# Another order of the steps of an expert tile, with rings for row numbers and scales, in a one-core decoder layer

**Profiler page.** How to read it: one execution, slowest core, us unless ns; L and a number is a source line. 1 busy time by engine, 2 the same in 40 slices (tenths; PEclk the granted TensorE clock), 3 DMA queues, 4 the chain that set the end, 5 groups by cost and what they waited for, 6 DMA issues and landing times.

```text
span 1081.1 us, 17493 instructions
## 1 busy us (share of the span) xinstructions
PE 950.8 (88%) x5345; PEld 719.1 (67%) x5345; DVE 687.3 (64%) x1389; ACT 498.0 (46%) x1691; POOL 562.8 (52%) x533
## 2 busy tenths in 40 slices
PE   5999699999998979998988998997879699789976
PEld 3757567677766757676756765765666577578765
DVE  1255666666678787778787769778436766244431
ACT  1212255555554545554554554554544634244440
POOL 1111545555566667766685668576458554133330
PEclk8978899999998999998998999999989899899998
DMA  9996166465523523432442363342113122033327
GB/s 284 243 243 180 41 194 210 142 220 159 158 79 103 149 87 98 145 102 84 120 132 84 103 175 104 96 124 54 30 52 98 34 62 67 0 91 92 93 81 233
DMA packets 79354, 130.97 MB, mean 121 GB/s; under 512 B 10624, under 2 KB 47936, under 8 KB 79264
## 3 DMA queue, kind: packets, MB, share of 16 engines
q1 hardware_dynamic: 62800, 82.76, 28.1%
q0 software_dynamic: 16464, 47.10, 13.9%
HBM read 71.98 MB, written 41.06 MB: 105 GB/s over the span
## 4 chain that ended last, share of the span: by engine, by line
PE 51%; POOL 16%; DVE 13%; issue 12%; ACT 4%; DMA 3%; SPq 0%; DVEq 0%; POOLq 0%; ACTq 0%
PE ps L1410 47%; POOL qa L639 5%; POOL p L644 3%; PE ps L1528 2%; DVE qt L852 2%; DVE nmax L858 2%; ACT p L1259 2%; DMA qs<-qt 2%; PE ps L1801 1%; DVE qa L849 1%; DVE ps L1092 1%; POOL hs L689 1%; PE ps L1825 1%; DVE oTl L870 1%; POOL e2b L665 1%
## 5 line engine op out<-in xcount | busy, mean ns | idle before, releaser
L644 POOL TENSOR_TENSOR p<-p,pinv 128x512 f32<-128x512 f32 x128 | 133.0, 1039 | 205.2 <-DVE pinv L865 204.7
L1259 ACT ACTIVATE p<-ps,nmax 128x128 f32<-128x128 f32 x512 | 180.8, 367 | 115.2 <-DVE nmax L858 113.0
L639 POOL TENSOR_TENSOR qa<-qa,qs 128x512 f32<-128x512 f32 x128 | 163.2, 1275 | 48.6 <-DMA qs<-qt 48.4
L1410 PEld LDWEIGHTS ps<-ka,qa 128*128 128x128 f32 x1024 | 139.7, 198 | 3.7
L1410 PE MATMUL ps<-ka,qa 128*128 128x128 f32 x1024 | 138.5, 279 | 0.0
L1273 ACT ACTIVATE oTh<-ps 128x256 fp32r<-128x256 f32 x128 | 49.1, 384 | 187.1 <-PE ps L1410 187.1
L1410 PE MATMUL ps<-qn1h,mw 128*128 128x512 f32 x256 | 115.2, 450 | 11.4 <-DVE mw L772 6.9
L849 DVE TENSOR_TENSOR qa<-ps,rope 128x512 f32<-128x512 f32 x128 | 87.1, 681 | 50.8 <-PE ps L1410 50.3
L1410 PE MATMUL ps<-pT,ckv 128*64 128x256 f32 x512 | 85.6, 413 | 30.4 <-ACT pT L1266 30.2
L1259 ACT ACTIVATION_READ_ACCUMULATOR p<-ps,nmax 128x1 f32 x512 | 105.0, 205 | 0.0
L1410 PE MATMUL ps<-oTh,wo 128*128 128x512 f32 x256 | 99.2, 428 | 1.7 <-DVE oTl L870 0.9
(11 more groups left out here) (230 smaller groups left out, 1972.4 us busy)
## 6 DMA issues: line engine op xcount, KB each, us to landing
mw<-mws POOLq DMA_DIRECT2D x24, 1024.0 KB, 5.6
hs<-hrow SPq DMA_DIRECT2D x64, 258.0 KB, 8.7
qs<-qt SPq DMA_DIRECT2D x256, 64.0 KB
wo<-wos POOLq DMA_DIRECT2D x24, 512.0 KB, 4.1
mws<-mw SPq DMA_DIRECT2D x8, 1024.0 KB, 8.1
raw_m<-in_head SPq DMA_DIRECT2D x8, 896.0 KB, 6.2
raw_v<-in_head SPq DMA_DIRECT2D x8, 640.0 KB, 6.0
rows<-hs SPq DMA_DIRECT2D x39, 129.0 KB, 2.1
```

The lines of the kernel that those rows point to most:

```text
L639: pool.tensor_tensor(query, query, qs[:, job % 2, :], ALU.subtract).then_inc(q_set, 1)
L644: pool.tensor_tensor(p[:, n % 3, :, :], p[:, n % 3, :, :], pinv[:, n % 3, :].unsqueeze(2).to_broadcast([128, HG, S]), ALU.mult).then_inc(s ...
L1259: last = act.activation(p[:, n % 3, hd, :], bank(S_BANK + n % 2)[:, hd * S:hd * S + S], ACT.Exp, bias=nmax[:, n % 2, hd:hd + 1], accum_out ...
L1410: return pe.matmul(out, lhsT, rhs, start=start, stop=stop, **kw)
```

**Starting point.**

| what | value |
|---|---|
| median of 3 runs | 1081.14 us (1081.01 to 1082.44) |
| the profiled execution, its span | 1082.88 us, 1081.1 us |
| granted TensorE clock, mean | 0.938 |
| first rT, last yrow | 935.60 us, 1050.7 us |
| TensorE idle ahead of the last shared down product, released by GpSimd's actl | 0.77 us |
| "issue" in the chain ahead of the first gate/up product | 0.68 us |
| TensorE idle by "issue" from 940 to 1055 us | 7.7 us, 4 times |
| ScalarE on a tile: hTh, gated, ah, yrow | 385, 317, 377, 473 ns |
| VectorE on a tile: row_at, hTl, acts, al | 159, 417, 338, 424 ns |

**Reference program.**

```python
router_logits = x @ Wr
probs = jax.nn.softmax(router_logits, axis=-1)
routing_weights, selected = jax.lax.top_k(probs, 2)          # of E = 8 experts
C = jnp.einsum('tk,tke->te', routing_weights, jax.nn.one_hot(selected, E))
expert_out = jax.vmap(lambda wg, wu, wd: silu(x @ wg) * (x @ wu) @ wd)(Wg, Wu, Wd)   # F = 176
moe_out = jnp.einsum('te,eth->th', C, expert_out)
shared = sigmoid(x @ Wsg) * (silu(x @ Sg) * (x @ Su) @ Sd)                            # FS = 704
out = x + moe_out + shared
```

**Change tried.** The four steps of a turn are done in the order of a tile's path (rT of i, gu of i-1, aT of i-2, dn of i-3), on TensorE, ScalarE and VectorE alike. Row numbers get a ring of 8 of their own, and scales are copied into one, so a row buffer is free when hTl of its tile is made, and not when its result has been scattered. Experts' numbers of the first 16 tiles are loaded ahead of the last two shared down products, and each later load is done one load ahead. Within a product, the low part of the left operand now comes second.

```diff
+AHEAD = 2
+META = 8
-        row_at = sb(after, "row_at", [128, RING], I32)
+        row_at = sb(after, "row_at", [128, META], I32)
+        row_w = sb(after, "row_w", [128, META])
 # SyncE
-                now(sp, y_out[i % RING], 16 * (i // RING))
+                now(sp, hTl_set, i - RING + 1)
                 sp.dma_start(rows[:, i % RING, :], ...
 # VectorE: now hTl (i), acts (i-1), al (i-2); before al, acts, hTl
+                if i < NT:
+                    dve.wait_ge(hTh_set, i + 1)
+                    dve.tensor_tensor(row_at[:, i % META:i % META + 1], rows[:, i % RING, D:D + 1], spare[:, i:i + 1],
+                                      ALU.min)
+                    dve.tensor_copy(row_w[:, i % META:i % META + 1], rows[:, i % RING, D + 1:])
+                    dve.tensor_tensor(hTl[:, i % 2, :], bank(ET_BANK)[:, 0:D], f32(hTh[:, i % 2, :]), ALU.subtract
+                                      ).then_inc(hTl_set, 1)
...
 # ScalarE: now hTh (i), gated (i-1), ah (i-2), yrow (i-3); before the reverse
-                                   scale=rows[:, j % RING, D + 1:]).then_inc(yrow_set, 1)
+                                   scale=row_w[:, j % META:j % META + 1]).then_inc(yrow_set, 1)
 # TensorE
+            def load_experts(j):
+                _, values = nc.values_load_multi_w_load_instructions(
+                    tabi[0:1, 1, j:min(j + AT_ONCE, NT)], engines=[mybir.EngineType.PE], min_val=0, max_val=E - 1,
...
+                expert.update(enumerate(values, j))
+            pe.wait_ge(table_set, 1)
+            for j in range(AHEAD):
+                load_experts(AT_ONCE * j)
             down(TILES - 2)
             down(TILES - 1)
...
             for i in range(NT + 3):
+                if i < NT:
+                    pe.wait_ge(rows_in[i % RING], 16 * (i // RING + 1))
+                    now(pe, hTl_set, i)
+                    # rT (i)
...
+                if i % AT_ONCE == 0 and AHEAD * AT_ONCE <= i + AT_ONCE < NT:
+                    load_experts(i + AT_ONCE)
+                if 0 <= i - 1 < NT:
+                    j = i - 1
+                    pe.wait_ge(hTl_set, j + 1)
+                    now(pe, acts_set, j)
+                    # gu (j): toks_h wh, toks_l wh, toks_h wl; before toks_h wh, toks_h wl, toks_l wh
...
                 # then aT (i-2), dn (i-3), unchanged but for their place and dn's order of parts
```

More of the change, by code:

```diff
@@ L758, in _ @@
                 pool.indirect_dma_start(
-                    ys_d, bass.IndirectOffsetOnAxis(row_at[:, i % RING:i % RING + 1], 0), yrow[:, i % YR, :],
+                    ys_d, bass.IndirectOffsetOnAxis(row_at[:, i % META:i % META + 1], 0), yrow[:, i % YR, :],
                     None, bounds_check=TOPK * TOK + NT * 128 - 1, oob_is_err=True).then_inc(y_out[i % RING], 16)
@@ L1183, in _ @@
                                       ).then_inc(acts_set, 1)
[L1184 to L1189, removed]
+                if 0 <= i - 2:
+                    j = i - 2
+                    dve.wait_ge(ah_set, j + 1)
+                    dve.tensor_tensor(al[:, j % 2, :], bank(EAT_BANK)[:, 0:256], f32(ah[:, j % 2, :]), ALU.subtract
+                                      ).then_inc(al_set, 1)
             for c in range(NCH):
@@ L1382, in _ @@
             for i in range(NT + 3):
+                if i < NT:
+                    act.wait_ge(rT_done, i + 1)
+                    now(act, gu_done, i - 1)
+                    act.activation(hTh[:, i % 2, :], bank(ET_BANK)[:, 0:D], ACT.Copy).then_inc(hTh_set, 1)
+                if 0 <= i - 1 < NT:
+                    j = i - 1
+                    act.wait_ge(gu_done, j + 1)
+                    now(act, acts_set, j - 1)
+                    act.activation(gated[:, j % 2, :], bank(EGU_BANK)[:, 0:FE], ACT.Silu).then_inc(gated_set, 1)
+                if 0 <= i - 2 < NT:
+                    j = i - 2
+                    act.wait_ge(aT_done, j + 1)
+                    now(act, dn_done, j - 1)
+                    act.activation(ah[:, j % 2, :], bank(EAT_BANK)[:, 0:256], ACT.Copy).then_inc(ah_set, 1)
                 if 0 <= i - 3:
@@ L1772, in _ @@
                     spread_gates(GATES_AT[h])
+            expert = {}
+            def load_experts(j):
+                _, values = nc.values_load_multi_w_load_instructions(
+                    tabi[0:1, 1, j:min(j + AT_ONCE, NT)], engines=[mybir.EngineType.PE], min_val=0, max_val=E - 1,
+                    skip_runtime_bounds_check_because="a sum over experts of which at most one is taken")
+                expert.update(enumerate(values, j))
+            pe.wait_ge(table_set, 1)
+            for j in range(AHEAD):
+                load_experts(AT_ONCE * j)
             down(TILES - 2)
@@ L1781, in _ @@
             pe.wait_ge(z_added, KT * NCH)
-            expert = {}
             for i in range(NT + 3):
+                if i < NT:
+                    pe.wait_ge(rows_in[i % RING], 16 * (i // RING + 1))
+                    now(pe, hTl_set, i)
+                    for k in range(KT):
+                        last = pe.transpose(bank(ET_BANK)[:, 128 * k:128 * (k + 1)],
+                                            rows[:, i % RING, 128 * k:128 * (k + 1)], ident[:, :])
+                    last.then_inc(rT_done, 1)
+                if i % AT_ONCE == 0 and AHEAD * AT_ONCE <= i + AT_ONCE < NT:
+                    load_experts(i + AT_ONCE)
+                if 0 <= i - 1 < NT:
+                    j = i - 1
+                    pe.wait_ge(hTl_set, j + 1)
+                    now(pe, acts_set, j)
+                    for k in range(KT):
+                        toks_h, toks_l = (a[:, j % 2, 128 * k:128 * (k + 1)] for a in (hTh, hTl))
+                        wh, wl = (eg[:, bass.ds(expert[j], 1), n, k, :].rearrange("p a n -> p (a n)") for n in range(2))
+                        out = bank(EGU_BANK)[:, 0:2 * FE]
+                        mm(out, toks_h, wh, k == 0, False)
+                        mm(out, toks_l, wh, False, False)
+                        last = mm(out, toks_h, wl, False, k == KT - 1)
+                    last.then_inc(gu_done, 1)
+                if 0 <= i - 2 < NT:
+                    j = i - 2
+                    pe.wait_ge(acts_set, j + 1)
+                    now(pe, al_set, j)
+                    for k in range(2):
+                        last = pe.transpose(bank(EAT_BANK)[:, 128 * k:128 * (k + 1)],
+                                            acts[:, j % 2, 128 * k:128 * (k + 1)], ident[:, :])
+                    last.then_inc(aT_done, 1)
                 if 0 <= i - 3:
@@ L1792, in _ @@
                         mm(out, rows_h, wh, k == 0, False)
-                        mm(out, rows_h, wl, False, False)
-                        last = mm(out, rows_l, wh, False, k == 1)
+                        mm(out, rows_l, wh, False, False)
+                        last = mm(out, rows_h, wl, False, k == 1)
                     last.then_inc(dn_done, 1)
[L1796 to L1827, removed]
             for c in range(NCH):
```

**Outcome.** The kernel now needs 1.5% less time.

The changed kernel takes 1064.51 us, the median of 4 runs (1060.92 to 1070.04), against 1081.08 us before: a ratio of 0.9849, 95% interval 0.9802 to 0.9897, so 16.6 us less. The profiled execution took 1062.47 us, with a span of 1060.7 us and a mean granted clock of 0.942.

What follows compares the result with a forecast made beforehand. The prediction took the expert stage to be bound by a loop of latencies. Saving 12.9 us there, losing 0.5 us by the loads and 1 us by the clock gave about 11.4 us less: 1069.7 us, range 1064 to 1076.

Steps and rivals of the forecast that it cites:

- The cause that it named: Expert tiles: a loop of latencies sets 2.54 us a tile; the new order cuts it to 2.2 us, saving 12.9 us.
- 3.2 us of loss by the loads ahead: Ahead of the last two shared down products: two loads cost 4.0 us, less the 0.77 us gap they fill.
- 1 us by the clock: Behind the long stop for the two loads ahead: a lower granted clock, 1 us added to the time.
- The larger row ring should change nothing: Row buffers of the expert tiles: no effect claimed, since TensorE waited for no row.
- the forecast's loop term: Loads of expert numbers in the expert loop: four stops of about 2 us and 0.68 us become three, saving 2.7 us.
- The rival: Expert stage: 2.54 us is truly work, the 4 us stop halves the clock for twelve down matmuls; 1084 us, slower 0.05.

**Why the prediction was right, and which terms were mis-sized.**

The forecast was 1069.7 us (1064 to 1076), faster; 1064.51 us was measured. The cause that it named is the one that the runs show. The time itself lies only 0.5 us inside the range, and two of the four runs, 1060.92 and 1062.47 us, lie below it: the tile gave 11.7 us where 12.9 us were forecast, while 3.2 us of loss by the loads ahead and 1 us by the clock did not come, and the clock gave 2.1 us instead.

- **The main cause: a loop of latencies cut by the order.** In the old order a gate/up product was followed by the next tile's row transposes, their ScalarE copy, the VectorE subtraction hTl, and only then the next gate/up product: 2.54 us a tile. The forecast read this loop from the starts of the instructions, although TensorE showed as 90% busy or more. It held. Moving a 128x1 VectorE instruction out of the loop, with nothing else changed in the old kernel, cut a tile from 2.54 to 2.46 us. In the new order hTl is ready 0.88 us before its product and a tile takes 2.20 us, the 2.2 us that the forecast had summed from TensorE's steps: it gave 0.2 us to the activation transposes, which take 0.13 us, and 0.14 us to the row transposes, which take 0.21 us there. Over the 34 steady tiles (the forecast counted 38 intervals) this gives 11.7 of the 16.2 us that the expert stage shrank. The Trainium skill, "Perfetto Trace Analysis" (its opening note), says that for judging how close a kernel is to roofline, matmul busy time is a bad metric because matmuls are pipelined; the trace agrees: from 950.27 to 957.93 us the old kernel's TensorE was busy for 7.39 of 7.66 us, and a seventh of the tile could still go.
- **"The larger row ring should change nothing" was the wrong step.** (The ring keeps its six buffers; it is only freed earlier.) It was argued from the old kernel, where TensorE waited for no row. In the new order the early release is a condition: with the row buffers freed only by the scatter, as before the change, and all else new, the kernel took 1094.07 us and the expert stage 130.2 us. The new order puts the row transposes of tile i ahead of the down product of tile i-3 in TensorE's queue, so a late row holds back the very scatter that frees the next buffer: 8.4 to 11.5 us around, once in three tiles. That the forecast held all the same is luck in this step: the change had the release with it.
- **The loads ahead were mis-sized: 3.2 us of loss forecast, none measured.** The forecast took two loads ahead of the shared down products to stop TensorE for 4.0 us there. The stretch from the shared expert's last ScalarE copy to the first row transposes is 6.79 us in the kernel before and after alike, and in a kernel that differs from the old one by the loads ahead alone. The trace of the kernel after shows the sequencer (PEldq) start its first load at 919.4 us, while matmuls given earlier still ran, and TensorE go on with a gap of 0.32 us. The load's own line (shortest, median and longest in ns, then the first and the last start):

```profile
L1780 PEldq TENSOR_LOAD <-tabi x5: 1939/2124/2186, 919.4 to 989.0; - x5
```

The timeline around the product behind the first two loads, and around a load inside the loop:

```profile
923.32 0.39 PE L1414 MATMUL ps<-acth,wfl 128*128 128x512 f32 x1
923.60 0.19 PEld L1414 LDWEIGHTS ps<-acth,wfh 128*128 128x128 f32 x1 [0.32 <-issue]
...
952.80 0.42 PE L1414 MATMUL ps<-eg,hTh 128*128 x1 [1.56 <-DVE hTl L1181]
```

  Two loads of 2.12 us, the median, from 919.4, end at about 923.6, where the weights of the next product load; the queued products covered them. The 0.32 us did not reach the end of the stretch, since the last shared down product waits for GpSimd all the same, for 0.57 us instead of 0.77. The last line is the product behind a load inside the loop, where TensorE stands still for 1.56 us. There the sequencer is barely ahead: the last load starts at 989.0 us, the row transposes given before it at 989.51 us, and the gate/up product behind it only at 991.23 us. The Trainium skill, "Perfetto Trace Analysis" (Sequencer Loop), says that the sequencer pushes engine instructions into a queue and runs control instructions itself; the trace agrees with these numbers.
- **Fewer and shorter stops** gave 2.1 us (7.4 us in four before, 5.3 us in three after), near the 2.0 us that the forecast's loop term implied for one stop less. With all five loads put back into the loop of the new kernel it still took 1067.14 us (1065.59 to 1072.88, within reach of the changed kernel's runs), and the stage 102.3 us against 100.2: by one profile of each, the loads ahead are worth about 2 us, and alone, in the old order, nothing that can be told (1080.27 against 1082.30 us, ratio 0.9985, 0.9969 to 1.0001).
- **The clock had the wrong sign.** The forecast added 1 us for a lower clock behind a long stop ahead of the shared down products. No such stop came, and the granted clock was 1.00 there, from 919.4 to 927.5 us. Inside the stage the old kernel's clock fell behind two of its four stops (a mean of 0.93 over eight tiles, 2.1 us together); after the change it stayed at 1.00 behind all three, and behind all four with the loads put back into the loop. This is read from one profile of each kernel, and nothing in the forecast held this gain.
- **The rival** held that TensorE's 2.54 us were truly work and that the stop ahead of the shared products would halve the clock: 1084 us. Both halves fell, the first by the 2.46 us tile of the moved instruction, the second by the unchanged 6.79 us and the clock of 1.00.

**What to carry to other kernels.**

In a pipeline of several tiles that one in-order queue works through, look for the step whose result goes out to other engines and is needed by the very next long step of the same queue; put a long step of another tile between them, and check by starts, not by busy time, how early each operand then is. The same reordering lengthens some buffer's life and puts new work in front of what frees it: trace each ring's loop again in the new order, as a wait that is absent before says nothing about after. A load of registers cost least here behind a long run of queued matmuls that need none of its numbers, and most in the loop, where little was queued.

**What was not expected of the hardware.**

TensorE's sequencer ran 4.2 us ahead of its matmuls: two loads begun at 919.4 us, ahead of a product whose weights loaded at 923.60 us, cost 0.32 us at most, while one such load in the loop left TensorE idle for 1.34 to 1.98 us.

A stop of about 1.9 us did not lower the granted clock each time: in the old order two of four stops were followed by eight tiles at a mean of 0.93, with the one VectorE instruction moved two of four as well, with the loads ahead alone three of three; in the new order none of three, and with the loads put back none of four. What decides it stays open. The length of a stop alone does not: in the old kernel TensorE was idle for 1.98 us at two of them, and the clock fell behind one and not behind the other. The new order's stops are shorter (1.31 to 1.59 us idle in its two kernels, 1.81 to 1.98 us in the old kernel), but no run separates that from its shorter tile.
